# Layer 3 attention: scores made a second time with keys in rows, the maximum added by matrix product

**Profile.** How to read it: one execution, slowest core, us unless ns; L and a number is a source line. 1 busy time by engine, 2 the same in 40 slices (tenths; PEclk the granted TensorE clock), 3 DMA queues, 4 the chain that set the end, 5 groups by cost and what they waited for, 6 DMA issues and landing times.

```text
span 332.9 us, 5120 instructions; the slowest of 8 cores (325.4 to 332.9 us)
## 1 busy us (share of the span) xinstructions
PE 297.0 (89%) x1873; PEld 187.5 (56%) x1873; DVE 177.1 (53%) x387; ACT 165.6 (50%) x341; POOL 53.4 (16%) x79
## 2 busy tenths in 40 slices
PE   5978999999988889799999989988988898999887
PEld 2456987644446335365555558953454464556685
DVE  0635664286566677467877258616741216614452
ACT  1632643367442667356677436554663174533422
POOL 1600076803679500000000000000000000000000
PEclk9977999999999999679999999999999999999999
DMA  7996000000000028100000054000000000000000
GB/s 172 311 326 220 2 2 2 1 0 2 0 0 0 7 65 165 28 2 2 2 1 2 3 213 188 2 0 3 0 0 2 0 0 2 1 2 0 0 2 8
DMA packets 3440, 14.46 MB, mean 43 GB/s; under 512 B 792, under 2 KB 1496, under 8 KB 3032
## 3 DMA queue, kind: packets, MB, share of 16 engines
q1 hardware_dynamic: 3416, 14.14, 13.9%
HBM read 13.48 MB, written 0.66 MB: 42 GB/s over the span
## 4 chain that ended last, share of the span: by engine, by line
PE 53%; DVE 17%; ACT 10%; issue 8%; DMA 4%; SPq 3%; POOL 3%; DVEq 0%; ACTq 0%; POOLq 0%
PE psum L850 5%; PE psum L1412 4%; PE psum L786 3%; PE psum L218 3%; PE psum L1029 3%; POOL big L1151 3%; PE psum L1471 3%; PE psum L230 3%; PE psum L1399 2%; PE psum L799 2%; SPq L1272 2%; ACT squares L243 2%; PE psum L2172 2%; DMA big<-laid_out 2%; DMA w_sb<-in_weights 2%
## 5 line engine op out<-in xcount | busy, mean ns | idle before, releaser
L218 PE MATMUL psum<-ident 128*128 128x512 bf16 x188 | 49.7, 379 | 0.0
L1529 DVE TENSOR_REDUCE negmax<-psum 128x1 f32<-128x384 f32 (+3 forms) x48 | 28.5, 598 | 17.0 <-PE psum L1402 16.3
L1029 PE MATMUL psum<-x_pad,w_sb 128*128 128x512 f32 x64 | 29.3, 598 | 0.5 <-DVE big L1101 0.5
L1496 ACT ACTIVATE expd<-psum,negmax 128x384 f32<-128x384 f32 (+3 forms) x41 | 20.9, 541 | 16.1 <-DVE negmax L1529 16.1
L218 PEld LDWEIGHTS psum<-ident 128*128 128x128 bf16 x188 | 18.1, 99 | 15.9 <-issue 1.8
L896 DVE TENSOR_REDUCE smax<-psum 128x4 f32<-128x308 f32 x28 | 13.2, 473 | 14.3 <-PE psum L786 14.3
L1399 PE MATMUL psum<-big 64*128 64x128 bf16 (+3 forms) x64 | 17.9, 320 | 3.2 <-DMA big<-laid_out 2.4
L850 PE MATMUL psum<-vals,probT 128*128 128x27 f32 (+7 forms) x148 | 20.4, 276 | 0.0
L1412 PE MATMUL psum<-w_sb,expd 128*128 128x128 f32 x106 | 18.6, 293 | 1.8 <-ACT probT L929 0.5
L850 PEld LDWEIGHTS psum<-vals,probT 128*128 128x128 f32 (+1 forms) x148 | 18.4, 191 | 1.9 <-issue 1.8
L786 PE MATMUL psum<-kheads,qT 128*128 128x308 f32 (+1 forms) x72 | 19.2, 385 | 0.3
(11 more groups left out here) (383 smaller groups left out, 610.5 us busy)
## 6 DMA issues: line engine op xcount, KB each, us to landing
w_sb<-in_weights SPq DMA_DIRECT2D x1, 3264.0 KB, 11.5
w_sb<-in_weights SPq DMA_DIRECT2D x1, 2048.0 KB, 17.9
w_sb<-in_weights SPq DMA_DIRECT2D x1, 1104.0 KB, 20.5
w_sb<-in_weights SPq DMA_DIRECT2D x1, 896.0 KB, 9.6
w_sb<-in_weights SPq DMA_DIRECT2D x1, 832.0 KB, 22.7
big<-laid_out SPq DMA_DIRECT2D x8, 96.0 KB
w_sb<-in_weights SPq DMA_DIRECT2D x1, 720.0 KB, 23.9
w_sb<-in_weights SPq DMA_DIRECT2D x1, 704.0 KB, 11.3
```

The source lines that it names most:

```text
L218: nc.tensor.matmul(bank[b].rearrange("p (n c) -> p n c", n=4), ident16[:, :], ident16[:, :].unsqueeze(1).broadcast_to([P, 4, P]), start=Tr ...
L1029: nc.tensor.matmul(bank[n], w("l0f_w1", 512 * e + P * blk, 512 * e + P * blk + P), x_all, start=True, stop=True)\
L1496: ins = nc.scalar.activation(l1a_exp[u % 3][:, keys * n:keys * n + keys], bank[u % 3][:, keys * n:keys * n + keys], ACT.Exp, bias=negmax[u ...
L1529: nc.vector.tensor_reduce(negmax[u % 3][:, 0:nh], bank[u % 3][:, 0:nh * keys].rearrange("p (h k) -> p h k", h=nh), X, ALU.max, negate=True ...
```

**Old kernel.**

| what | value |
|---|---|
| median of 3 runs | 333.99 us (333.04 to 348.31) |
| profiled execution, its own time | 334.7 us |
| span of its slowest core | 332.9 us |
| PE busy | 297.0 us (89%) |
| PE weight load busy | 187.5 us |
| DVE busy | 177.1 us |
| ACT busy | 165.6 us |
| POOL busy | 53.4 us |
| L1529, maxima of layer 3, DVE | 28.5 us, 48 instructions |
| L1412, transposes of layer 3, PE | 28.2 us in 160 instructions |

**Task.**

```python
q = gelu(rope(x @ wqr + bqr)); k = gelu(rope(x @ wkr + bkr))   # per head
ckv = gelu(x @ wkv + bkv); v = ckv @ wv + bv
scores = einsum('bhqd,bhkd->bhqk', q, k) / sqrt(8)
scores = where(causal, -inf, scores)
attn = softmax(scores, axis=-1)
out = einsum('bhqk,bhkd->bhqd', attn, v).reshape(b, s, E) @ wo + bo
```

**Modification.** The loop becomes 24 rounds (8 head pairs, 3 strips of query tiles), each with both heads of a pair in two neighbouring banks. In each round PE makes the scores with queries in rows, and DVE takes the negative maximum of them. POOL splits that maximum into three bf16 parts, PE turns them into rows, ACT copies them to SBUF. Five rounds later PE makes the same scores again with keys in rows, adds the mask and, with a product of ones (3 rows) by the maximum's parts, the negative maximum of each query; ACT takes the exponential of it, and the value products read that directly. Transposes of probabilities, their copies and the ring are gone. Four head pairs instead of two have their stacks made by PE. Value products are as wide as a strip (up to 512 queries) instead of 128. Semaphores were merged under common names to make room for the new ones.

```diff
+            nc.gpsimd.memset(ones16[:, :], 1.0).then_inc(sig("l1a_constants"), 1)
...
+        PAIRS = 8
+        STRIPS = [[(3, 0)], [(2, 0), (0, 384)], [(1, 0)]]
+        ROUNDS = 3 * PAIRS
+        LAG, WEIGHTED_LAG = 5, 2
...
+        L1A_ORDER = []
+        for r in range(ROUNDS + LAG):
+            L1A_ORDER += [("max", r)] if r < ROUNDS else []
+            L1A_ORDER += [("turned", r - LAG)] if r >= LAG else []
+        def round_banks(kind, r):
+            at = 1024 * (L1A_ORDER.index((kind, r)) % 3)
+            return psum[:, at:at + 1024].rearrange("p (b k) -> p b k", b=2)
+        def round_free_pe(pe, kind, r):
+            at = L1A_ORDER.index((kind, r)) - 3
+            if at >= 0:
+                kind, r = L1A_ORDER[at]
+                pe.wait_ge(sig("l1a_negmax" if kind == "max" else "self_exp"), r + 1)
...
+        ones16 = sb("ones16", [P, P], BF16)
+        PARTS_AT = 64 + 3
+        max_parts = soft[0][:, 0:NT * P].bitcast(BF16)
+        max_rest = [sb(f"max_rest{i}", [P, NT, 2]) for i in range(2)]
+        negmax2 = [sb(f"negmax2_{i}", [P, NT, 2]) for i in range(2)]
+        def max_part(n, s):
+            return max_parts[:, NT * P * (n % 2):NT * P * (n % 2) + NT * P].rearrange("p (i b c) -> p i b c", i=NT, b=2)[:, :, :, s]
+        def max_lhsT(n, i):
+            at = NT * P * (n % 2) + P * i
+            return max_parts[:, at:at + PARTS_AT]
+        def max_rows(n):
+            return expd[0][:, 256 * (n % 2):256 * (n % 2) + 256].bitcast(BF16)
...
-        BY_SELECT = 2
+        BY_SELECT = 4
...
+        STACK_STEPS = {1: 4, 3: 5, 5: 6, 7: 7}
...
-            for step in range(len(L1A_UNITS) + 8):
-            ...
+            for step in range(weighted_step(3 * PAIRS // 2 - 1) + 3):
+                if step in STACK_STEPS:
+                    n = STACK_STEPS[step]
+                    pe.wait_ge(sig("l1a_stacked_" + stack_copier(n - 1 if n > 4 else 2)), (n + 1) // 2 if n > 4 else 2)
+                    l1a_stack_pe(pe, n)
+                for n in batches_at(step - 2):
+                    l1a_by_token_pe(pe, n)
+                if step % 3 == 1 and step >= 4 and (step - 4) // 3 < PAIRS:
+                    l1a_max_pe(pe, (step - 4) // 3)
+                if step < ROUNDS:
+                    l1a_scores_pe(pe, step)
+                if 1 <= step <= 3:
+                    pe.wait_ge(sig("l1a_stacked_act"), 2)
+                    keep_clock_up(pe, 1, 7)
+                if 0 <= step - LAG < ROUNDS:
+                    l1a_turned_pe(pe, step - LAG)
+                for m in range(3 * PAIRS // 2):
+                    if weighted_step(m) == step:
+                        l1a_weighted_pe(pe, m)
...
+        def half_rows(b, n=ROWS):
+            return slice(ROWS * b, ROWS * b + n)
+        def l1a_scores_pe(pe, r):
+            n = r // 3
+            if n < BY_SELECT:
+                pe.wait_ge(sig("l1a_stacked_dve"), n + 1)
+                pe.wait_ge(sig("l1a_stacked_act"), n + 1)
+            else:
+                pe.wait_ge(sig("l1a_stacked_late"), STACKED_LATE)
+            round_free_pe(pe, "max", r)
+            banks, strips = round_banks("max", r), STRIPS[r % 3]
+            for i, at in strips:
+                for b in range(2):
+                    nc.tensor.matmul(banks[:, b, at:at + l1a_len(i)], stacks[1][half_rows(b), n, P * i:P * i + P],
+                                     stacks[0][half_rows(b), n, 0:l1a_len(i)], start=at == 0, stop=False, skip_group_check=True)
+            first, tiles = l1a_len(strips[0][0]) - P, len(strips)
+            for b in range(2):
+                mm = nc.tensor.matmul(banks[:, b, first:first + P * tiles].rearrange("p (t k) -> p t k", t=tiles), ident16[:, :],
+                                      hidden16[:, :].unsqueeze(1).broadcast_to([P, tiles, P]), start=False, stop=True, skip_group_check=True)
+            mm.then_inc(sig("self_scores"), 1)
+        def l1a_turned_pe(pe, r):
+            n = r // 3
+            round_free_pe(pe, "turned", r)
+            banks, strips = round_banks("turned", r), STRIPS[r % 3]
+            for i, at in strips:
+                k = NT - 1 - i
+                for b in range(2):
+                    nc.tensor.matmul(banks[:, b, at:at + l1a_len(i)], stacks[0][half_rows(b), n, P * k:P * k + P],
+                                     stacks[1][half_rows(b), n, P * k:T], start=at == 0, stop=False, skip_group_check=True)
+            for b in range(2):
+                own = banks[:, b, :].rearrange("p (t q) -> p t q", t=NT)[:, 0:3 * len(strips) - 2:3]
+                nc.tensor.matmul(own, hidden16[:, :], ident16[:, :].unsqueeze(1).broadcast_to([P, len(strips), P]),
+                                 start=False, stop=False, skip_group_check=True)
+            if r % 3 == 0:
+                pe.wait_ge(sig("l1a_max_kept"), n + 1)
+            for i, at in strips:
+                for b in range(2):
+                    mm = nc.tensor.matmul(banks[:, b, at:at + l1a_len(i)], ones16[half_rows(b, 3), :],
+                                          max_rows(n)[half_rows(b, 3), P * (NT - 1 - i):T], start=False, stop=True, skip_group_check=True)
+            mm.then_inc(sig("self_transposed"), 1)
+        def l1a_max_pe(pe, n):
+            pe.wait_ge(sig("l1a_max_parts"), 4 * n + 4)
+            if n == 0:
+                pe.wait_ge(sig("l1a_stacked_act"), 2)
+            else:
+                pe.wait_ge(sig("l1a_max_kept"), n)
+                done = [m for m in range(len(L1A_BATCHES)) if weighted_step(L1A_BATCHES[m][2] - 1) + 2 <= 3 * n + 4]
+                if done:
+                    pe.wait_ge(sig("self_divided"), len(done))
+            for i in range(NT):
+                mm = nc.tensor.matmul(bank[7][0:PARTS_AT, P * i:P * i + P], max_lhsT(n, i), ident16[:, :], start=True, stop=True)
+            mm.then_inc(sig("l1a_max_turned"), 1)
+        def l1a_weighted_pe(pe, m):
+            g, x = m // 3, m % 3
+            if m == 0:
+                pe.wait_ge(sig("self_v_kept"), 1)
+                pe.wait_ge(sig("l1a_stacked_act"), BY_SELECT)
+                pe.wait_ge(sig("l1a_stacked_dve"), BY_SELECT)
+            if x == 0 and g:
+                pe.wait_ge(sig("l1a_slots_kept"), g)
+            if x == 0 and g == PAIRS // 2 - 1:
+                pe.wait_ge(sig("self_divided"), g)
+                pe.wait_ge(sig("l1a_max_kept"), PAIRS)
+            pe.wait_ge(sig("self_exp"), 3 * (2 * g + 1) + x + 1)
+            for i, at in STRIPS[x]:
+                k = NT - 1 - i
+                for b, first, end in result_parts(g, k):
+                    for j in range(HEADS4):
+                        mm = nc.tensor.matmul(bank[b][SLOT * j:SLOT * j + SLOT, first:end], vals_self[:, k, l1a_head(HEADS4 * g + j), :],
+                                              l1a_exp(2 * g + j // 2, x)[:, j % 2, at + first - P * k:at + end - P * k],
+                                              start=k == 0, stop=k == NT - 1, skip_group_check=True)
+            mm.then_inc(sig("self_weighted"), 1)
...
+                if step % 3 == 1 and step >= 4 and (step - 4) // 3 < PAIRS:
+                    n = (step - 4) // 3
+                    act.wait_ge(sig("l1a_max_turned"), n + 1)
+                    if n >= 2:
+                        act.wait_ge(sig("self_transposed"), 3 * (n - 2) + 3)
+                    nc.scalar.activation(max_rows(n)[0:PARTS_AT, :], bank[7][0:PARTS_AT, :], ACT.Copy).then_inc(sig("l1a_max_kept"), 1)
+                r = step - LAG
+                if 0 <= r < ROUNDS:
+                    n, x = r // 3, r % 3
+                    act.wait_ge(sig("self_transposed"), r + 1)
+                    if n >= 2:
+                        act.wait_ge(sig("self_weighted"), 3 * ((n - 2) // 2) + x + 1)
...
+                if step < ROUNDS:
+                    n = step // 3
+                    dve.wait_ge(sig("self_scores"), step + 1)
+                    if step % 3 == 0 and n >= 2:
+                        dve.wait_ge(sig("l1a_max_parts"), 4 * (n - 2) + 4)
+                    for i, at in STRIPS[step % 3]:
+                        ins = nc.vector.tensor_reduce(negmax2[n % 2][:, i, :], round_banks("max", step)[:, :, at:at + l1a_len(i)], X,
+                                                      ALU.max, negate=True)
+                    ins.then_inc(sig("l1a_negmax"), 1)
...
+            nc.gpsimd.memset(max_parts, 0.0).then_inc(sig("l1a_constants"), 1)
+            pool.wait_ge(sig("l1a_constants"), L1A_CONSTANTS)
+            for n in range(PAIRS):
+                l1a_max_parts_pool(pool, n)
+        def l1a_max_parts_pool(pool, n):
+            neg, rest = negmax2[n % 2][:, :, :], max_rest[n % 2][:, :, :]
+            pool.wait_ge(sig("l1a_negmax"), 3 * n + 3)
+            if n >= 2:
+                pool.wait_ge(sig("l1a_max_turned"), n - 1)
+            nc.gpsimd.tensor_copy(max_part(n, 0), neg).then_inc(sig("l1a_max_parts"), 1)
+            pool.wait_ge(sig("l1a_max_parts"), 4 * n + 1)
```

(165 more changed lines are left out.)

15 lines of the change are left out of this document (8 added, 7 removed).

**Forecast.** PE was taken to bound layer 3's loop: 34 us for eight pairs, 10 for value products, 52 with transposes and waits, 5 for filling and end: 57 serial or 45 overlapped. Taken as 49 instead of 67: 316 us, range 307 to 328.

**Effect.** The edit saved 3.3% of the run time.

The changed kernel takes 322.92 us (median; 322.53 to 340.66) against 333.9 us before: ratio 0.967, 95% interval 0.964 to 0.970, so 11.0 us less. In some runs of a kernel cores of one die show a lower clock and the time is longer (340.66 us in this pair): a median or a range can hold such a run, a ratio and its interval never do.

A forecast was written before the change was run, and what follows sets the result against it.

The forecast's parts named there:

- PE bounds the loop, DVE and ACT do not: Layer 3's score loop: PE sets the time; DVE's maxima near 28.5 us and ACT's exponentials some 23 us do not.
- The late DMA and the low clock after it are worth 8 us: Layer 3's loop, PE stopped until 136.6 us: 2.4 us idle, then about 5 lost at the low clock, 8 us given.
- The parts may be added: Layer 3's loop: the new score work and the four pairs' stacks, with 8 us for stall and clock, counted in one sum.
- The halves of the array may overlap: PE's products of the two 64-row halves in layer 3's loop: 3840 columns a pair go if they overlap, 13 us less.
- 0.1 us is paid once per wait: PE's products in layer 3's loop: 512 bf16 columns cost about 0.21 us, plus 0.1 us once per wait.
- The sum, a loop of 49 us from 67, 18 less: Layer 3's loop: 57 us serial or 45 overlapped, taken as 49, which is 18 less than 67.
- Slower if gaps open and the clock falls: Layer 3's loop: serial halves, waits for the maximum, clock halved for a third: 74 us, 341 in all; slower has 0.05.

**Why the prediction was right in direction and 7 us too low.**

The forecast was 316 us within 307 to 328; measured were 322.92 against 333.9. The main cause of the gain is that PE's work for a head shrank. Transposes of f32 probabilities, 0.56 us for 512 key columns of a head, gave way to a second scores product and one that adds the maximum, which run for both heads of a pair at once in the two halves of the array: without the value products, 512 key columns of a head took 0.99 us of PE before and 0.70 us after. Layer 3's loop at an undisturbed clock fell from 61.8 us (the kernel before with only the stacks of four pairs made by PE) to 55.3 us. That is two thirds of the gain: that intermediate kernel took 330.22 us, 3.4 of the 11 us, and the step from there to the change is some 7 us. The other third is the further stacks; by the one core of before that kept its clock, nearly all of it is a clock that no longer falls.

- *PE bounds the loop, DVE and ACT do not.* Right: PE was busy 5.00 of each 5 us between 135 and 165 us, DVE 1.9 to 3.7. DVE's maxima took about 26 us and ACT's exponentials 21.2 us, where the forecast had 28.5 and 23.
- *The late DMA and the low clock after it are worth 8 us.* Oversized, and read from one core. With the further stacks alone the clock stayed 1.00 and no wait was left, but the time fell by 3.4 us. The slowest core's dip was taken at full size (2.4 us idle and 5 of clock), the work of twelve more selection products, 0.21 us each or 2.6 us, at nothing. One core of before kept its clock through the stall and had a loop of 62.4 us against 61.8 with the further stacks, so the stall by itself was nearly paid for by those products. And three cores had their low clock from the loop's start, granted 0.50 from 122 to 130 us on core 3, with no stall at all.
- *The parts may be added.* They may not. The further stacks alone gave 3.4 us, but the new loop alone, with two pairs' stacks, gave nothing: its fastest run of four took 335.96 us. The loop reached the third pair earlier, PE stood still for 8.8 us on the core that was read, and its clock stayed 0.50 for more than 10 us after.
- *The halves of the array may overlap, worth 13 us; 57 us for the loop if not, 45 if so.* They do. Two products of 512 columns took 0.32 us together, and 0.54 us with both put on the same half. By the Trainium skill, "TensorEngine Tiling (Array Packing)", section Key Properties, different tiles can load weights and multiply in parallel; this trace agrees.
- *0.1 us is paid once per wait.* This step failed, and it is the main reason why the overlapping loop took 55.3 us and not 45. The 0.107 us is paid at each change of form, from 64 rows to 128, from 128 to 3, from 3 to 64, with a wait or without: five times a round, 24 rounds, 12.8 us, and again around value products, where the sum had 8 us for all waits and the transposes by token together. With mask products of 64 rows at the same columns three of the five gaps vanished and the loop took 50.5 us, the kernel 316.69. With the maximum's product of 64 rows too, and so none of the five, it took 49.05 us, and the kernel 315.21: 6.3 of the 10.3 us between 45 and 55.3 are shown to be these changes. The same section of that page says that changing the tiling mode drains the engine. The trace fits that: it shows the lost time, 0.107 us, though not the draining itself.
- *The sum, a loop of 49 us from 67, 18 less.* Measured: 55.3 us, from 62.4 to 66.6 us. The loop before was read from a core with a long dip. The 49 us lay between the overlapped 45 and the serial 57, so part of the gaps' cost was hidden in doubt about the halves. That the time fell inside the range is in part luck: the halves overlapped in full, which alone would have given 45, while the gaps and the further stacks cost more than the sum held.
- *Slower if gaps open and the clock falls.* It did not happen in the change, whose clock was 1.00 throughout the loop. The danger was real, though: the clock fell with both heads on one half (370.97 us), while PE was busy without a break, and with the late DMA (335.96 us).

Open: 72 gaps of 0.107 us are 7.7 us, and taking them away gave 4.8; waits that rose by 1.4 us and the first rounds, which DVE sets, may account for the rest, but the split was not measured.

**What to carry to other kernels.**

Two heads in the two halves of the array cost the columns of one, but each switch between products of different row counts costs 0.107 us here, as much as 256 columns at a granted clock of 1.00: group products by form, or pad and split the small ones to the form of their neighbours, before counting columns. When a loop is made faster, move up what feeds it in the same step, since PE's wait of 2.4 us for a transfer became one of 8.8 us, and the clock charged again for it. Before pricing a clock dip, look at where it begins on every core, and subtract the work that avoids it.

**What the runs showed of the hardware that was not expected.**

- Between two groups of products with different row forms (64 and 128, 128 and 3, 3 and 64) PE loses 0.107 us, with no semaphore between them and with different banks. Between groups of 64 rows it loses about 0.01 us (512 columns in 0.22 us). At a granted clock of 0.50 the loss is the same 0.11 us (0.54 us for 0.43 us of columns).
- A PE that is busy without a break can lose its clock. With 64-row products in one half only, one after the other, the granted clock went from 1.00 at 128 us to 0.50 at 132 us (1.2 GHz of 2.4) and stayed so up to 215 us, with PE busy 5.00 of 5 us. With the same products spread over both halves it was 1.00 in the whole loop. In the kernel before such products also ran one at a time, but with 128-row transposes between them, and PE kept 1.00 while busy 5.00 of 5 us (155 to 160 us).
- After a stall of 8.8 us the clock was 0.50 until past 145 us, though PE was busy again from about 134 us on. In the kernel before, a stall of 1.7 to 2.8 us was followed by a low clock on four cores and by 1.00 on a fifth, and three cores fell at the loop's start without a stall, so the same program had loops of 62.4 to 66.6 us on eight cores. What sorts the cores is open.
